# Gated cross-attention and experts on eight cores: attention with fp32 row tiles and turned scores, experts with stationary fp32 weights

### What is the reference?

```python
x = x + tanh(g_xattn[0]) * attention(ln(x), ctx)      # 16 heads of 16, keys = 375 context + 112 own
x = x + tanh(g_ffn[0])   * experts(ln(x))
x = x + tanh(g_xattn[1]) * depool(ln(x), ctx, lens)   # one 256x256 matmul and a scan over patches
x = x + tanh(g_ffn[1])   * bitlinear_ffn(ln(x))       # ternary W1 (256->1024), gelu, ternary W2 (1024->256)

# attention
attn = softmax(einsum('bhnd,bhmd->bhnm', q * 16 ** -0.5, k))
out = einsum('bhnm,bhmd->bhnd', attn, v) @ w_proj.T + b_proj
# experts: 16 routed (top 4) and a shared one twice as wide; 128 hidden units each
g = sigmoid(xf @ gate_w.T); topv, topi = top_k(g, 4); combine = scatter(topv / sum(topv))
h = silu(einsum('td,edh->eth', xf, e_win)) * einsum('td,edh->eth', xf, e_vin) * combine.T[:, :, None]
routed = einsum('eth,ehd->td', h, e_wout)
shared = silu(xf @ ws_in) * (xf @ vs_in) @ ws_out
# bitlinear: weights round(W / mean|W|) clipped to -1..1, activations to 8 bits by row
```

### What was edited?

The attention works on four heads at a time. Queries and keys stay fp32, the four heads of a group lie in four strips of 32 partitions (16 rows each). One set of score matmuls gives the maximum only (one reduction for four heads); the negated maximum is turned by one transpose and added to the queries as a 17th row against a row of ones in the keys. Sixteen matmuls with the keys stationary then give the scores already turned, one exponential covers the four heads, and the values have a 17th column of ones, which gives the sums. The probabilities are no longer transposed or copied. In the experts, all splits of weights and activations go; the fp32 weights are stationary in eight 128x128 blocks and the activations (112 columns) move, so the hidden values come out turned; each down product is scaled by its weight and added to the tokens by VectorE. The normalisation is applied before the transposes. The ternary weights are rounded by ScalarE (two passes) and clipped by VectorE in four pieces, the loads come in another order, and the context keys are loaded once and not three times. The tail from the depool matmul on keeps its order.

```diff
...
@@ -47,24 +44,22 @@
     6, 2, 1, 3, 2, 2, 10, 3, 18, 1)
 H_PIECES = ((0, 512), (512, 768), (768, H4))
...
-GROUPS = ((0, 2, 0, 4, 5), (2, 2, 1, 4, 6), (4, 4, 2, 5, 6))
-UP = 2 * 2 * 2 * HID
-POOL_HIGH = 3
-SLOTS, OWN_SLOTS = 5, 3
-S_BANKS = (0, 7, 1, 2)
+PIECES = 4
+PIECE = 2 * H4 // 2
+ROUND_AT = {3: (0,), 4: (1,), 5: (2,), 6: (3,)}
+CLIP_AT = {5: (0,), 6: (1,), 7: (2,), 8: (3,)}
+QK_HALF = 2 * 2 * 2 * GH * DH
 MAGIC = 1.5 * 2.0 ** 23
...
@@ -264,28 +211,24 @@
         @block.sync
         def _(sp):
             sp.dma_start(xs[0:T, :], x).then_inc(in_x, 16)
+            for j in range(GH):
+                sp.dma_start(keys[STRIP * j:STRIP * j + DH + 1, :, 0:S], kctx[j]).then_inc(in_k, 16)
+            sp.dma_start(wqk[:, 1, 0:QK_HALF], wqk_in[1]).then_inc(in_qk[1], 16)
+            sp.dma_start(wv[:, :, :], wv_in).then_inc(in_wv, 16)
...
@@ -304,285 +247,159 @@
...
-            def split(b, halves=(0, 1)):
-                if b == OWN_SLOTS - 1:
-                    pool.wait_ge(s["tkq_pe"], 2 * len(GROUPS))
-                if OWN_SLOTS <= b < SLOTS:
-                    pool.wait_ge(s["s_pe"], NH)
-                if b >= SLOTS:
-                    pool.wait_ge(s["up_pe"], b - SLOTS + 1)
-                for half in halves:
-                    at = slice(half * UP // 2, (half + 1) * UP // 2)
-                    if b < POOL_HIGH:
-                        pool.wait_ge(in_ffn[b], 16)
-                        highs[0] += 1
-                        g.tensor_scalar(w_part(b, 0)[:, at], ffn[:, b, at], 1.0, 0.0, ALU.mult, ALU.add)\
-                            .then_inc(s["w_hi_pool"], 1)
-                        pool.wait_ge(s["w_hi_pool"], highs[0])
-                    else:
-                        pool.wait_ge(s["w_hi"], b - POOL_HIGH + 1)
-                    g.tensor_tensor(w_part(b, 1)[:, at], ffn[:, b, at], w_part(b, 0)[:, at].bitcast(F32), ALU.subtract)\
-                        .then_inc(s["w_split"], 1)
...
-            def exp(n):
-                act.wait_ge(s["max_dve"], n + 1)
-                if n >= 4:
-                    act.wait_ge(s["tr_pe"], n - 3)
-                a.activation(probs[0:T, n % 4, 0:KEYS], scores_of(n)[0:T, 0:KEYS], ACT.Exp, bias=nm[0:T, n:n + 1],
-                             accum_out=psum[0:T, 0, n:n + 1]).then_inc(s["exp_act"], 1)
...
-            def probs_out(n):
-                act.wait_ge(s["tr_pe"], n + 1)
-                if n >= 8:
-                    act.wait_ge(s["av_pe"], n // GH - 1)
-                a.activation(turned_probs(n)[0:CH, :], bank(3 + n % 2)[0:CH, 0:4 * T], ACT.Copy)\
-                    .then_inc(s["pt_act"], 1)
...
+            def exp(g):
+                act.wait_ge(s["st_pe"], g + 1)
+                if g >= 2:
+                    act.wait_ge(s["av_pe"], g - 1)
+                at = first_bank(g)
+                a.activation(probsT[0:CH, g % 2, :, :], PS[0:CH, at:at + GH, 0:4 * T], ACT.Exp, scale=DH ** -0.5)\
...
-            def weights_high(b):
-                act.wait_ge(in_ffn[b], 16)
-                if b == OWN_SLOTS - 1:
-                    act.wait_ge(s["tkq_pe"], 2 * len(GROUPS))
-                elif b < SLOTS:
-                    act.wait_ge(s["s_pe"], NH)
-                else:
-                    act.wait_ge(s["up_pe"], b - SLOTS + 1)
-                a.activation(w_part(b, 0), ffn[:, b, 0:UP], ACT.Copy).then_inc(s["w_hi"], 1)
...
+            def round_weights(piece):
+                k, w_, q_, cols = piece_of(piece)
+                if piece == 0:
+                    act.wait_ge(s["ws_dve"], 1)
+                a.activation(w_[:, cols], w_[:, cols], ACT.Identity, bias=magic[:, :], scale=wsc[:, 1, k:k + 1])\
+                    .then_inc(s["round_act"], 1)
+                act.wait_ge(s["round_act"], piece + 1)
+                a.activation(q_[:, cols], w_[:, cols], ACT.Identity, bias=minus_magic[:, :]).then_inc(s["int_act"], 1)
...
@@ -595,109 +412,75 @@
...
+            def heads_of(g, which, at, first):
+                half = g // 2
                 for k in range(2):
-                    last = mm(bank(at)[0:T, 0:2 * pairs * STRIP], xT[:, k * T:(k + 1) * T],
-                              wqkv[:, half, k, columns:columns + 2 * pairs * STRIP], start=k == 0, stop=k == 1)
-                last.then_inc(s["qkv_pe"], 1)
+                    for j in range(GH):
+                        column = (which * 2 + k) * 2 * GH * DH + (g % 2) * GH * DH + j * DH
+                        last = mm(bank(at)[STRIP * j:STRIP * (j + 1), first:first + T],
+                                  wqk[:, half, column:column + STRIP], xT[:, k * T:(k + 1) * T],
+                                  start=k == 0, stop=k == 1)
+                last.then_inc(s["k_pe" if which else "q_pe"], 1)
...
-                if n in (2, 3):
-                    pe.wait_ge(s["lo_dve"], n)
-                if n >= 4:
-                    pe.wait_ge(s["exp_act"], n - 3)
-                mm(scores_of(n)[0:T, 0:KEYS_EVEN], qst[0:ROWS, n // 2, n % 2, :], kst[0:ROWS, n // 2, :],
-                   start=True, stop=True).then_inc(s["s_pe"], 1)
...
-            def probs_t(n):
-                pe.wait_ge(s["exp_act"], n + 1)
-                if n >= 2:
-                    pe.wait_ge(*pt_done(n - 2))
-                elif n == 0:
...
-                else:
-                    pe.wait_ge(s["k_act"], 2)
+            def scores(g):
+                if g >= 2:
+                    pe.wait_ge(s["exp_act"], g - 1)
+                for j in range(GH):
+                    strip = slice(STRIP * j, STRIP * j + DH)
+                    last = mm(bank(first_bank(g) + j)[0:T, 0:KEYS], queries[strip, g, :], keys[strip, g, 0:KEYS],
+                              start=True, stop=True)
+                last.then_inc(s["s_pe"], 1)
+            def nm_t(g):
+                pe.wait_ge(s["max_dve"], g + 1)
+                tr(bank(first_bank(g))[:, 0:T], nm[0:T, g, :, :].rearrange("t j r -> t (j r)"), ident[0:T, 0:T])\
+                    .then_inc(s["nm_pe"], 1)
+            def scores_t(g):
+                pe.wait_ge(s["shift_dve"], g + 1)
                 for c in range(NCH + 1):
-                    last = tr(bank(3 + n % 2)[0:CH, c * T:(c + 1) * T], probs[0:T, n % 4, c * CH:(c + 1) * CH],
-                              ident[0:T, 0:T])
-                last.then_inc(s["tr_pe"], 1)
-            def values(gr):
-                if gr == 0:
-                    pe.wait_ge(s["v_pad"], 1)
-                    pe.wait_ge(s["v_own"], 1)
-                    pe.wait_ge(s["k_act"], 3)
-                if gr == 1:
-                    pe.wait_ge(s["q_act"], 2)
-                if gr >= 2:
-                    pe.wait_ge(s["o_dve"], gr - 1)
-                if gr == 3:
-                    pe.wait_ge(s["dist_act"], 1)
-                for j in range(GH):
-                    pe.wait_ge(*pt_done(gr * GH + j))
+                    for j in range(GH):
+                        strip = slice(STRIP * j, STRIP * j + DH + 1)
+                        last = mm(bank(first_bank(g) + j)[0:CH, c * T:(c + 1) * T],
+                                  keys[strip, g, c * CH:(c + 1) * CH], shifted[strip, g, :], start=True, stop=True)
+                last.then_inc(s["st_pe"], 1)
+            def values(g, at):
+                pe.wait_ge(s["exp_act"], g + 1)
                 for c in range(NCH + 1):
                     n_keys = CH if c < NCH else T
                     for j in range(GH):
-                        last = mm(bank(5 + gr % 2)[32 * j:32 * j + 32, 0:T], vst[0:n_keys, c, gr * GH + j, :],
-                                  turned_probs(gr * GH + j)[0:n_keys, c * T:(c + 1) * T], start=c == 0,
-                                  stop=c == NCH)
+                        last = mm(bank(at)[STRIP * j:STRIP * (j + 1), 0:T], vst[0:n_keys, c, g * GH + j, :],
+                                  probsT[0:n_keys, g % 2, j, c * T:(c + 1) * T], start=c == 0, stop=c == NCH)
                 last.then_inc(s["av_pe"], 1)
-            def rinv_t(gr):
-                pe.wait_ge(s["rexp_pool"], gr + 1)
-                if gr == NG - 1:
-                    pe.wait_ge(s["exp_act"], 14)
-                tr(rinv_of(gr), rexp[0:T, gr % 2, :, :].rearrange("t h r -> t (h r)"), ident[0:T, 0:T])\
-                    .then_inc(s["rinv_pe"], 1)
-            def project(gr):
-                pe.wait_ge(s["o_dve"], gr + 1)
-                if gr == 0:
-                    pe.wait_ge(in_proj, 16)
-                    pe.wait_ge(s["exp_act"], 15)
-                last = mm(bank(1)[0:T, 0:D], oT[:, gr, :], wproj[:, gr, :], start=gr == 0, stop=gr == NG - 1)
-                if gr == NG - 1:
+            def denominators(first, last):
+                pe.wait_ge(s["sums_dve"], last)
+                mm(bank(1)[:, first * T:last * T], select, sums[:, first:last, :].rearrange("p g t -> p (g t)"),
+                   start=True, stop=True).then_inc(s["den_pe"], 1)
+            def project(g):
```

(188 more changed lines are left out.)

695 lines of the change are left out of this document (225 added, 470 removed).

### What does the profiler show before the change?

One profiled execution on the slowest core, in us unless ns is written; L12 is line 12 of the kernel. 1 busy time (PEld: TensorE's weight loads), 2 busy tenths in 40 slices (PEclk: granted clock), 3 DMA queues, 4 the chain that ended last, 5 costly groups with the idle time before them and its releaser, 6 DMA issues.

```text
span 97.6 us, 1833 instructions; the slowest of 8 cores (95.4 to 97.6 us)
## 1 busy us (share of the span) xinstructions
PE 74.3 (76%) x458; PEld 50.6 (52%) x458; DVE 67.2 (69%) x153; ACT 47.6 (49%) x111; POOL 42.9 (44%) x62
## 2 busy tenths in 40 slices
PE   1950879697897959699980399992699987989960
PEld 0210758475584837574750277870577753434440
DVE  0306263799779597556799882799998946649750
ACT  1510644679798785699390386860302822205020
POOL 6230045488758993593897000899500001320000
PEclk9999999999999999999999859999669999999997
DMA  1999999999999999999960000000000000000001
GB/s 18 146 236 250 273 211 234 248 219 259 332 410 351 290 338 344 336 290 336 340 267 33 0 7 0 7 0 0 0 0 0 0 0 0 7 0 0 0 0 47
DMA packets 3865, 14.22 MB, mean 146 GB/s; under 512 B 576, under 2 KB 1168, under 8 KB 3488
## 3 DMA queue, kind: packets, MB, share of 16 engines
q1 hardware_dynamic: 3568, 13.78, 48.7%
q10 hardware_dynamic: 288, 0.33, 1.5%
HBM read 14.00 MB, written 0.11 MB: 145 GB/s over the span
## 4 chain that ended last, share of the span: by engine, by line
PE 39%; DVE 20%; issue 12%; ACT 10%; DMA 10%; POOL 2%; SPq 2%; POOLq 1%; DVEq 1%; ACTq 0%
DMA early<-wqkv 10%; PE banks L805 8%; PE banks L789 8%; DVE ranks L1069 6%; PE banks L660 4%; PE banks L706 4%; ACT probs L464 4%; DVE nm L919 3%; PE banks L681 3%; PE banks L610 2%; PE banks L798 2%; PE banks L617 2%; ACT L423 1%; DVE wsc L1087 1%; DVE above L1101 1%
## 5 line engine op out<-in xcount | busy, mean ns | idle before, releaser
L376 POOL TENSOR_TENSOR parts<-ffn_sb,parts 128x512 fp32r<-128x512 f32 x12 | 15.3, 1289 | 9.1 <-ACT parts L503 8.2
L706 PE MATMUL banks<-onesb 128*128 128x512 bf16 x50 | 14.5, 419 | 2.1 <-POOL ones L315 2.1
L660 PE MATMUL banks<-cst_sb,probs 112*125 112x112 f32 x64 | 10.3, 284 | 3.6 <-ACT probs L464 3.6
L660 PEld LDWEIGHTS banks<-cst_sb,probs 112*125 112x125 f32 x64 | 8.2, 188 | 6.2 <-issue 5.7
L919 DVE TENSOR_REDUCE nm<-banks 112x1 f32<-112x487 f32 x16 | 10.2, 656 | 1.6 <-PE banks L648 1.5
L563 ACT ACTIVATE shared_tail<-banks,rs 112x256 f32<-112x256 f32 x9 | 4.3, 474 | 14.5 <-DVE shared_tail L1041 7.3
L464 ACT ACTIVATE probs<-banks,nm 112x487 f32<-112x487 f32 x16 | 10.5, 669 | 0.7 <-DVE nm L919 0.7
L805 PE MATMUL banks<-ffn_sb,shared_tail 128*112 128x256 f32 x36 | 10.5, 422 | 0.5 <-ACT shared_tail L557 0.5
L798 PE MATMUL banks<-cst_sb,shared_tail 112*128 112x112 f32 x18 | 3.5, 279 | 7.1 <-DVE shared_tail L1041 7.1
L706 PEld LDWEIGHTS banks<-onesb 128*128 128x128 bf16 x50 | 5.1, 104 | 6.9 <-issue 3.2
L328 POOL TENSOR_TENSOR keys_queries<-early,keys_queries 32x750 fp32r<-32x750 f32 x3 | 5.1, 1712 | 7.4 <-ACT keys_queries L436 7.1
(11 more groups left out here) (173 smaller groups left out, 162.3 us busy)
## 6 DMA issues: line engine op xcount, KB each, us to landing
ffn_sb<-ffn SPq DMA_DIRECT2D x9, 768.0 KB, 22.8
early<-w SPq DMA_DIRECT2D x2, 1024.0 KB, 18.8
rows_sb<-rows SPq DMA_DIRECT2D x1, 897.8 KB, 19.0
early<-kctx SPq DMA_DIRECT2D x2, 281.2 KB, 8.9
early<-kctx SPq DMA_DIRECT2D x1, 562.5 KB, 13.4
early<-wqkv SPq DMA_DIRECT2D x2, 256.0 KB, 10.1
wproj_sb<-wproj SPq DMA_DIRECT2D x1, 512.0 KB, 20.6
vraw<-vctx SPq DMA_DIRECT2D x1, 384.0 KB, 11.4
```

Source lines behind the costliest of these rows:

```text
L376: g.tensor_tensor(w_part(b, 1)[:, at], ffn[:, b, at], w_part(b, 0)[:, at].bitcast(F32), ALU.subtract)\
L660: last = tr(bank(3 + n % 2)[0:CH, c * T:(c + 1) * T], probs[0:T, n % 4, c * CH:(c + 1) * CH], ident[0:T, 0:T])
L706: mm(bank(to), onesb[:, 0:128], onesb[:, :], start=True, stop=True)
```

### How fast was the old version?

| | |
|---|---|
| time, median of 3 (lowest to highest) | 99.14 us (98.41 to 99.92) |
| time of the profiled execution | 99.52 us |
| its span, slowest core (all cores) | 97.6 us (95.4 to 97.6) |
| busy: TensorE matmul, VectorE, ScalarE, GpSimd | 74.3, 67.2, 47.6, 42.9 us |
| bytes read from HBM | 14.00 MB |
| first scores matmul starts | 16.66 us |
| first expert matmul starts | 46.18 us |
| last expert matmul ends (chain) | 80.70 us |
| mean granted clock, 0 to 44 us; 56 to 76 us; 76 to 98 us | 1.00; 0.84; 0.97 |

### What happened to the run time?

New time over old: 1.304, so slower.

The kernel after takes 128.88 us (128.13 to 129.78, 4 runs), the kernel before 99.09 us (98.41 to 99.92, 4 runs): 1.304 times as long (1.290 to 1.318). The forecast was 90.5 us, 84 to 100.

A forecast was written before the change was run, and what follows sets the result against it. The prediction priced three stretches: attention, bound by engines taking turns per head (6 us gained before the experts), experts (2.5 us gained) and an unchanged 17 us tail. 99.1 - 6 - 2.5 = 90.6, so about 90.5 us, range 84 to 100.

The forecast's parts named there:

- the projections start earlier: Before the attention: keys are loaded once, so projections start earlier; part of the experts beginning at about 40 us, not 46.2.
- two groups of heads in flight: Attention: a group of four heads has a chain of 8.5 us; with two in flight, four groups take some 20 us.
- 7 us for values, division, projection and normalisation: End of the attention: these steps take some 7 us before the experts begin at about 40 us.
- the ranks of the kernel before: Experts before the change: ranks wait 5.38 us on VectorE while GpSimd splits weights; the prediction said this goes.
- Strips of rows: Attention scores: matmuls in different row strips run side by side, giving 1.1 us for scores, 2.0 for turned scores per group.
- the rival of the prediction: Attention: row strips don't run side by side, 5 us more per group, end at about 104 us; slower given 0.16.
- The experts: Expert stretch: nine pairs take 30.6 us, with start and waits 32, against 34.5 before; 2.5 us gained.
- a pair's up products: Experts: 16 instructions of 112 columns at 0.16 us each, so 2.5 us a pair instead of 1.39.
- start and waits: Experts: 1.5 us on top of the 30.6 us for nine pairs, making 32.
- The tail: After the experts: stays at 17 us.

### Why was the prediction wrong?

**The outcome.** The changed kernel takes 128.9 us against 99.1, and all that it loses lies ahead of the experts. The forecast was 90.5 us, 38.4 us too low. Two costs that it had no term for make up most of that: the loads of the keys (15 us) and TensorE's clock (8 us that fillers, matmuls on constants which add no result, gave back, and some 6 more). Another 2 us are a normalisation beside GpSimd's memsets. Some 7 us are left, in the order of the attention and in its end, which the forecast had too short.

**Main cause: key loads of 17 rows.** The prediction said that the projections start earlier as the keys are loaded once, and its sum leaves the attention's start at about 13 us (experts at 40, less 20 and 7). That took fewer bytes (0.4 MB for 1.15 MB) for keys that are there in time. But four loads of 17 rows moved at some 25 GB/s and landed at 25.1 us; TensorE waited 13 us for them. With the keys padded to 32 rows and nearly double the bytes, they landed 5.9 us after issue (the last by 9.8 us), the first scores started at 13.1 us, and the kernel took 114.2 us: 14.7 of the 29.8 us of slowdown. With the values in 128 rows as well, not 125, and the projection weights in 32 rows, not 17, it took 113.75 us, 0.4 us less, which is within the spread of single times. The kernel before loads its keys in 96 rows and its values in 128. The Trainium skill, page "DMA: Bandwidth & Descriptors", section "Why a DMA increments its semaphore by 16 and not by 1", says that a transfer is spread over the largest number of engines up to 16 that divides its slowest dimension; 17 rows would then go over one engine. The trace agrees: from 12 to 16 us, when the issue of the next load had not ended (15.6 us), 0.07 of the 16 engines' time was busy, about one engine, at 24 GB/s.

**Second cause: the clock.** The terms of the sum came from rows at full clock, and the prediction let it stay there. On the slowest core TensorE's clock was granted at 0.50 (1.2 GHz) through the whole attention. On others it came back to 1.00 for some us at about 31, right after 64 projection matmuls in strips of 32 columns, and stood at 0.50 from 36 us on. The wait for the keys alone doesn't do it: with 60 full matmuls (bf16, 128x128, 512 columns) in that wait the attention began at 1.00 and was back at 0.50 within 8 us, and the kernel still took 126.1 us; with the keys padded, and so without the wait, all eight cores stood at 0.50 from 25 to 40 us. Nor is it idle time: with fast loads, no memsets beside the normalisation and 40 fillers of 32x32 in the attention, TensorE was busy for 97% of a stretch of the attention and the clock stood at 0.50 (116.7 us, timed once, with all eight cores at a mean of 0.78 to 0.80). The same number of fillers with the same columns but 128x128 brought the mean clock to 0.92 to 1.00 by core and the time to 103.5 us. The change is what makes the work thin: scores and turned scores run in strips of 16 or 17 rows, where the kernel before had 96 rows in its scores and 64 transposes of 112 rows, at a clock of 1.00. The full clock is worth 11 to 13.5 us on a core (109.1 to 111.9 us by core without fillers, 98.4 on the one core that held 1.00, both with fast loads). In the kernel's time full fillers gained 8.2 us (113.75 to 105.5), of which up to 0.9 can be the chip: the kernel before took 99.85 us beside the one and 98.95 beside the other.

**The order and the end of the attention.** The prediction had two groups of heads in flight, 20 us for four, and behind them 7 us for values, division, projection and normalisation, so that the experts begin at 40. With fast loads and full fillers, on the core that held the full clock, they begin at 52.7. There the first scores start at 13.2 us, as the sum has it; the four groups take 25.3 us to the end of the last exponential (20 forecast), and the rest takes 14.3 (7 forecast). The single instructions were no longer than forecast. But the queue of TensorE puts the scores of the next group behind the turned scores of this one, and these wait for values of an older group to leave the same bank, so each round runs in series: 8.9 us at half clock and 6.4 at full clock with fillers in it. At the end the last group's values wait 5.9 us in the queue behind the reciprocal and the projection of the first three, two reciprocals of 336 and 112 columns alone take 2.27 and 0.87 us, and the rest is a chain of short steps. This step was wrong even with the clock and the loads mended.

**A term not seen.** The normalisation of the input now runs while GpSimd clears tiles. With one memset left out and the other put behind it, it takes 0.41 us on VectorE and not 2.68, and the kernel 103.5 us and not 105.5. It is the same behaviour that the prediction read from the ranks of the kernel before (5.38 us beside GpSimd's splits; 0.43 after). The Trainium skill, page "SBUF — State Buffer", section "SBUF: two separate sides", says that a VectorE instruction in one of its two-port modes, or one with two inputs in SBUF beside a GpSimd instruction that reads SBUF, shares a pair of ports with GpSimd, and that whichever starts first holds it for the whole instruction while the other is blocked. The trace agrees in that VectorE's instruction ended at 8.40 us, 0.14 us behind the second memset; in which mode it ran no trace shows.

**What held.** Strips of rows do run side by side: eight instructions of 487 columns, four heads, take 1.03 us at full clock (1.1 forecast), and 32 turned scores 1.14 us (2.0 forecast). So the rival of the prediction (matmuls in strips of rows don't overlap, 104 us) came true in none of its steps, although the kernel is slower. The experts took 30.4 us for the 32 forecast, in part by luck: a pair's up products took 1.77 us, not 2.5, which is 6.6 us less for nine pairs, and start and waits took 6.6 us where 1.5 were forecast (ScalarE's rounding stands ahead of the activation at 94 to 96.4 us, and the last adds run in series). Nine times 2.5 and 0.87 is also 30.3 and not the 30.6 of the forecast. The tail stayed at 17 us.

**What stays open.** With fast loads, no memsets and the clock nearly full the changed kernel takes 103.5 us, 4.5 us above the kernel before. It is 13 us above the forecast. On the core that held its clock it finished at 95.9 us and on the slowest at 101.8, so some 6 us are the rest of the clock. The other 7 are the order and the end of the attention (on that core the experts begin at 50.3 us and not at 40), less what the experts gained. Both were read from the trace and not taken apart by a run. Which of the thin matmuls weighs most on the clock wasn't tried. Strips of 32 columns are the less likely ones: the kernel before had its values in them at a clock of 1.00, and the projections in them were followed by a rise. The fillers were thin in rows and columns at once, so they don't tell the two apart.

### What carries over to other kernels?

Look at the number of rows of every load, and pad it if need be, as here to 32: from the first issue four loads of 17 rows took 23.6 us to land, and four of 32 rows with nearly twice the bytes at most 8.3. Before a matmul is cut into small strips, ask what the clock will do: four strips side by side took no longer than forecast, but the clock fell to half in a stretch of strips of 16 and 17 rows, and fillers on the whole array held it up in part where fillers of 32x32 did not. When a chain is priced, walk through the engine's queue in order of program and count which groups can really be in flight, to the last step behind the last group.

### What was not expected of the hardware?

TensorE, busy for 97% of 20 us, stood at half its clock while its work was thin (32x32 fillers between strips of 16 and 17 rows and of 32 columns; mean of the run 0.78 to 0.80); with the same fillers at 128x128 the mean of the run was 0.92 to 1.00. Fillers held the clock on some cores and not on others in the same execution: cores of one program finished at 98.4 us with clock 1.000 and at 103.8 us with 0.901. A reciprocal on VectorE took 2.27 us for 336 columns, where a copy of 112 took 0.28 and a product of 336 took 0.51.
